# Pairs 10 to 12 rounded on ScalarE again, with a new order of steps on every engine

### Which function is being tuned?

```
x = x + _layernorm(attention(_layernorm(x)))        # 32 query heads of 16 over 8 key heads, rotary, masked
x = x + _layernorm(base_and_experts(_layernorm(x))) # x @ base_W.T + top-2 of 28 LoRA experts of rank 8
x = x + _layernorm(taylor_and_ffn(_layernorm(x)))   # 6 orders of a Taylor sum + silu(x@g.T)*(x@u.T)@d.T, 1248 wide
x = x + _layernorm(gated_ffn(_layernorm(x)))        # silu(x1)*x2 @ w3.T + b3, 512 wide
```

### Which lines change?

GpSimd casts only pairs 7 to 9; ScalarE casts 10 to 12. ORDER is replaced as a whole; the work in it is the same. Below are the head of the list and the lines with w.10 to w.12. In the head, ScalarE's steps were `bias.0 norm.0 w.0 xhi.0 w.0.1 bias.0.1 w.1 evac.0 w.1.1 w.2 w.2.1` and are `bias.0 norm.0 bias.0.1 move.0 xhi.0 w.0 w.0.1 w.1 w.1.1 w.2 w.2.1 evac.0`; `evac` is the copy of the values out of PSUM, `xhi` and `xlo` the parts of the transposed x, `stats.1` the second tile's mean and variance.

```diff
-HI_ON_POOL = range(7, 13)
+HI_ON_POOL = range(7, 10)
...
-stats.0 warm.0 warm.1 bias.0 norm.0 warm.2 warm.3 warm.4 w.0 warm.5 xhi.0 w.0.1 xlo.0 bias.0.1 stats.1 warm.6
-w.1 warm.7 warm.8 evac.0 w.1.1 w.2 warm.9 warm.10 w.2.1 move.0 w.3 w.3.1 norm.1 w.4 w.4.1 xhi.1 lntr.0 warm.11
-ropek.0 w.5 warm.12 rope.0 warm.13 xlo.1 move.1 qhi.0 kv.0 warm.20 qlo.0 max.0 kkeep.0 warm.21 max.1 ropek.1
-max.2 plo.0 warm.22 w.5.1 qkeep.0 warm.23 max.3 warm.14 rope.1 kv.0.1 plo.1 qkeep.0.1 max.4 kv.0.2 kv.0.3 plo.2
...
-exp.12 w.10 exp.13 max.14 scores.9 probt.7 qkeep.1.3 scores.10 probt.8 orders.0 qtr.1.2 pv.6 w.10.1 bstat.0
-phi.11 pv.7 scores.11 max.15 qtr.1.3 cen.0 w.11 probt.9 ctxtr.0 exp.14 probt.10 scores.12 phi.12 plo.11 dense.0
-w.11.1 back.0 scores.13 plo.12 exp.15 w.12 dense.0.1 dense.0.2 xlo.0.1 scores.14 dense.0.3 pv.8 max.16 w.12.1
...
+warm.0 stats.0 bias.0 warm.1 norm.0 bias.0.1 xlo.0 warm.2 warm.3 stats.1 warm.4 warm.5 move.0 warm.6 xhi.0 w.0
+warm.7 warm.8 w.0.1 warm.9 w.1 warm.10 warm.11 w.1.1 w.2 w.2.1 evac.0 w.3 norm.1 w.3.1 ropek.0 rope.0 w.4 w.4.1
+xhi.1 lntr.0 warm.12 warm.13 kkeep.0 warm.20 warm.21 kv.0 warm.22 qhi.0 xlo.1 w.5 qlo.0 w.5.1 warm.23 w.6 max.0
+max.1 ropek.1 qkeep.0 warm.14 qkeep.0.1 w.6.1 qkeep.0.2 warm.15 max.2 evac.1 warm.16 exp.0 exp.1 warm.17 warm.18
...
+exp.8 ctx.3 plo.5 max.8 pv.0 phi.7 ctx.5 probt.1 qkeep.1.1 w.10 scores.4 plo.6 max.9 exp.9 plo.7 scores.5 phi.8
+max.10 probt.2 ctx.7 probt.3 pv.1 scores.6 exp.10 qtr.1 cmul.7 max.11 w.10.1 exp.11 plo.8 max.12 chi.0 phi.9
+probt.4 scores.7 w.11 pv.2 qtr.1.1 pv.3 probt.5 probt.6 scores.8 w.11.1 max.13 qkeep.1.2 exp.12 pv.4 clo.0
...
+plo.11 probt.8 qtr.1.2 exp.14 pv.7 w.12 phi.12 scores.11 exp.15 qtr.1.3 probt.9 back.0 scores.12 w.12.1 xhi.0.1
```

More of the change, by code:

```diff
@@ L69 @@
 ORDER = """
-stats.0 warm.0 warm.1 bias.0 norm.0 warm.2 warm.3 warm.4 w.0 warm.5 xhi.0 w.0.1 xlo.0 bias.0.1 stats.1 warm.6
-w.1 warm.7 warm.8 evac.0 w.1.1 w.2 warm.9 warm.10 w.2.1 move.0 w.3 w.3.1 norm.1 w.4 w.4.1 xhi.1 lntr.0 warm.11
-ropek.0 w.5 warm.12 rope.0 warm.13 xlo.1 move.1 qhi.0 kv.0 warm.20 qlo.0 max.0 kkeep.0 warm.21 max.1 ropek.1
-max.2 plo.0 warm.22 w.5.1 qkeep.0 warm.23 max.3 warm.14 rope.1 kv.0.1 plo.1 qkeep.0.1 max.4 kv.0.2 kv.0.3 plo.2
-w.6 max.5 w.6.1 warm.15 evac.1 warm.16 qkeep.0.2 exp.0 q.0 exp.1 phi.0 qlo.1 q.0.1 q.0.2 qkeep.0.3 q.0.3 warm.17
@@ L75 @@
[L75 to L79, removed]
@@ L80 @@
-scores.7 clo.0 w.9.1 chi.0 probt.5 max.12 pv.3 qtr.1.1 pv.4 max.13 exp.11 probt.6 phi.10 scores.8 pv.5 plo.10
-exp.12 w.10 exp.13 max.14 scores.9 probt.7 qkeep.1.3 scores.10 probt.8 orders.0 qtr.1.2 pv.6 w.10.1 bstat.0
-phi.11 pv.7 scores.11 max.15 qtr.1.3 cen.0 w.11 probt.9 ctxtr.0 exp.14 probt.10 scores.12 phi.12 plo.11 dense.0
-w.11.1 back.0 scores.13 plo.12 exp.15 w.12 dense.0.1 dense.0.2 xlo.0.1 scores.14 dense.0.3 pv.8 max.16 w.12.1
-xhi.0.1 probt.11 scores.15 phi.13 w.13 pv.9 probt.12 phi.14 scores.16 lntr.0.1 exp.16 plo.13 probt.13 pv.10
@@ new lines @@
+warm.7 warm.8 w.0.1 warm.9 w.1 warm.10 warm.11 w.1.1 w.2 w.2.1 evac.0 w.3 norm.1 w.3.1 ropek.0 rope.0 w.4 w.4.1
+xhi.1 lntr.0 warm.12 warm.13 kkeep.0 warm.20 warm.21 kv.0 warm.22 qhi.0 xlo.1 w.5 qlo.0 w.5.1 warm.23 w.6 max.0
+max.1 ropek.1 qkeep.0 warm.14 qkeep.0.1 w.6.1 qkeep.0.2 warm.15 max.2 evac.1 warm.16 exp.0 exp.1 warm.17 warm.18
+w.7 w.7.1 phi.0 kv.0.1 plo.0 warm.19 qkeep.0.3 kkeep.1 exp.2 max.3 kv.0.2 rope.1 kv.0.3 w.8 exp.3 q.0 q.0.1
+w.8.1 w.9 phi.1 qhi.1 max.4 q.0.2 cmul.1 phi.2 q.0.3 exp.4 plo.1 lntr.1 ktr.0 q.1 kv.1 kv.1.1 kv.1.2 kv.1.3
@@ new lines @@
+max.5 qlo.1 exp.5 qtr.0 plo.2 phi.3 qkeep.1 qtr.0.1 ctx.1 max.6 phi.4 exp.6 qtr.0.2 cmul.3 qtr.0.3 scores.0
+plo.3 phi.5 scores.1 w.9.1 q.1.1 q.1.2 probt.0 max.7 cmul.5 scores.2 exp.7 phi.6 ktr.1 scores.3 plo.4 q.1.3
+exp.8 ctx.3 plo.5 max.8 pv.0 phi.7 ctx.5 probt.1 qkeep.1.1 w.10 scores.4 plo.6 max.9 exp.9 plo.7 scores.5 phi.8
+max.10 probt.2 ctx.7 probt.3 pv.1 scores.6 exp.10 qtr.1 cmul.7 max.11 w.10.1 exp.11 plo.8 max.12 chi.0 phi.9
+probt.4 scores.7 w.11 pv.2 qtr.1.1 pv.3 probt.5 probt.6 scores.8 w.11.1 max.13 qkeep.1.2 exp.12 pv.4 clo.0
@@ new lines @@
+phi.10 exp.13 plo.9 pv.5 scores.9 qkeep.1.3 phi.11 probt.7 plo.10 scores.10 max.14 bstat.0 pv.6 cen.0 max.15
+plo.11 probt.8 qtr.1.2 exp.14 pv.7 w.12 phi.12 scores.11 exp.15 qtr.1.3 probt.9 back.0 scores.12 w.12.1 xhi.0.1
+ctxtr.0 w.13 probt.10 scores.13 plo.12 dense.0 dense.0.1 scores.14 xlo.0.1 dense.0.2 max.16 max.17 dense.0.3
+w.14 probt.11 plo.13 phi.13 pv.8 scores.15 exp.16 probt.12 pv.9 ctx.11 pv.10 pv.11 phi.14 lntr.0.1 exp.17
+probt.13 w.14.1 plo.14 scores.16 w.15 scores.17 max.18 route.0 plo.15 max.19 hlo.0 pv.12 phi.15 max.20 probt.14
@@ new lines @@
+moeh.0 plo.16 exp.18 ctx.15 moeh.0.1 moeh.0.2 plo.17 hhi.0 scores.18 bstat.0.1 moeh.0.3 probt.15 pv.13 phi.16
+exp.19 scores.19 pv.14 base.0 cmul.11 phi.17 base.0.1 max.21 base.0.2 moet.0 scores.20 probt.16 probt.17 w.15.1
+base.0.3 max.22 exp.20 phi.18 cen.0.1 pv.15 cmul.15 w.16 exp.21 phi.19 orders.0 plo.18 back.0.1 moed.0 scores.21
+probt.18 pv.16 scores.22 probt.19 w.16.1 probt.20 plo.19 xlo.0.2 max.23 xhi.0.2 plo.20 exp.22 phi.20 pv.17
+lntr.0.2 pv.18 phi.21 exp.23 scores.23 plo.21 probt.21 tayin.0 tayin.0.1 tayin.0.2 tayin.0.3 phi.22 probt.22
@@ new lines @@
+w.17 pv.19 g.0 phi.23 probt.23 g.0.1 g.0.2 pv.20 w.17.1 pv.21 chi.1 g.0.3 u.0 move.1 cmul.19 hhi.0.1 powers.0
+plo.22 pv.22 pv.23 plo.23 u.0.1 ctxtr.1 ctx.19 tayt.0 ctx.23 dense.1 clo.1 dense.1.1 dense.1.2 silu.0 dense.1.3
+hlo.0.1 cmul.23 tayd.0 bstat.1 tayd.0.1 cen.1 tayd.0.2 w.18 xhi.1.1 tayt.0.1 w.18.1 u.0.2 hhi.0.2 back.1
+lntr.1.1 xlo.1.1 tayd.0.3 w.19 u.0.3 moeh.1 hlo.0.2 w.19.1 w.20 moeh.1.1 moeh.1.2 moeh.1.3 base.1 htr.0 tayd.0.4
+w.20.1 base.1.1 hmul.0 moet.1 base.1.2 route.1 hhi.1 base.1.3 tayd.0.5 moed.1 tayd.0.6 g.0.4 hlo.1 g.0.5 g.0.6
@@ new lines @@
+lntr.1.2 w.21 w.21.1 d.0 d.0.1 u.0.4 bstat.1.1 w.22 w.22.1 hhi.0.3 tayin.1 cen.1.1 tayin.1.1 tayin.1.2 tayin.1.3
+g.1 back.1.1 d.0.2 g.1.1 w.23 w.23.1 xhi.1.2 u.0.5 tayt.1 g.0.7 g.1.2 u.0.6 hhi.1.1 w.24 silu.0.1 u.0.7 w.24.1
+d.0.3 tayt.1.1 tayd.1 hlo.0.3 g.1.3 tayd.1.1 xlo.1.2 tayd.1.2 w.25 powers.1 hhi.1.2 htr.0.1 tayd.1.3 hlo.1.1
+hmul.0.1 hhi.0.4 u.1 w.25.1 u.1.1 silu.1 u.1.2 tayd.1.4 hlo.1.2 u.1.3 tayd.1.5 w.26 w.26.1 w.27 tayd.1.6 w.27.1
+u.1.4 d.0.4 u.1.5 hlo.0.4 g.1.4 g.0.8 w.28 hmul.1 u.1.6 w.28.1 hmul.1.1 g.1.5 silu.1.1 g.1.6 w.29 w.29.1 u.1.7
@@ new lines @@
+g.0.9 w.30 g.1.7 hmul.0.2 d.0.5 w.30.1 d.0.6 u.0.8 hhi.1.3 htr.1 g.0.10 hlo.0.5 u.0.9 hlo.1.3 u.0.10 d.0.7
+u.0.11 bstat.0.2 g.0.11 silu.0.2 hlo.1.4 w.31 hhi.0.5 d.1 g.1.8 htr.0.2 g.1.9 u.1.8 u.1.9 d.0.8 hhi.1.4 d.1.1
+cen.0.2 d.1.2 hmul.1.2 d.0.9 d.1.3 htr.1.1 silu.1.2 w.31.1 u.1.10 w.32 u.1.11 g.1.10 back.0.2 hlo.1.5 g.1.11
+w.32.1 xlo.0.3 d.1.4 d.1.5 htr.1.2 xhi.0.3 hhi.1.5 lntr.0.3 d.1.6 bstat.1.2 d.1.7 w.33 w.33.1 g.0.12 cen.1.2
+u.0.12 xhi.1.3 d.1.8 d.1.9 u.0.13 back.1.2 xlo.1.3 move.0.1 g.0.13 silu.0.3 w.34 hmul.0.3 g.0.14 silu.1.3
@@ L109 @@
+hlo.0.6 hmul.1.3 hhi.0.6 w.34.1 u.0.14 lntr.1.3 u.0.15 g.0.15 hhi.1.6 g.1.12 g.1.13 g.1.14 g.1.15 cen.0.3 u.1.12
+htr.0.3 move.1.1 u.1.13 u.1.14 hlo.1.6 u.1.15 d.0.12 d.0.13 htr.1.3 bstat.0.3 back.0.3 d.0.14 d.0.15 bstat.1.3
+d.1.12 d.1.13 d.1.14 cen.1.3 back.1.3 d.1.15
 """
```

### What does the profiler show before the change?

The page is one execution under the profiler, slowest core; times in us unless marked ns, Lnnn a source line. Parts: engine busy times, 40 slices in busy tenths (PEclk is TensorE's granted clock), DMA queues, the critical chain, the costliest instruction groups (busy, mean ns, idle before and its releaser), DMA issues.

```text
span 169.9 us, 2846 instructions; the slowest of 8 cores (167.0 to 169.9 us)
## 1 busy us (share of the span) xinstructions
PE 152.7 (90%) x976; PEld 122.7 (72%) x976; DVE 106.3 (63%) x247; ACT 103.5 (61%) x216; POOL 110.3 (65%) x119
## 2 busy tenths in 40 slices
PE   6759999769997999699989999999999999999970
PEld 5447786658775978487768778888897888878750
DVE  5257955999998999999346552832101445474653
ACT  3474999999997887985146946056309177043311
POOL 8619889975697995479147999054956884950011
PEclk9996999999999999999999999999999999999998
DMA  3894556642123232089400565403371740000003
GB/s 113 215 327 155 168 218 180 176 130 92 38 62 123 52 115 84 5 259 348 138 0 20 188 204 183 150 0 123 123 224 32 225 141 0 2 0 4 0 0 123
DMA packets 6354, 20.14 MB, mean 119 GB/s; under 512 B 706, under 2 KB 1090, under 8 KB 6340
## 3 DMA queue, kind: packets, MB, share of 16 engines
q1 hardware_dynamic: 6340, 19.96, 36.8%
HBM read 19.43 MB, written 0.52 MB: 117 GB/s over the span
## 4 chain that ended last, share of the span: by engine, by line
PE 62%; ACT 14%; DVE 13%; DMA 4%; issue 3%; SPq 1%; POOL 1%; DVEq 0%; ACTq 0%
PE bank L334 32%; PE bank L962 10%; PE bank L342 8%; PE bank L955 7%; ACT probs L522 5%; DMA weights_raw<-w 4%; ACT weights_hi_lo L477 2%; ACT probs_hi L530 2%; DVE minus_max L680 2%; DVE bn_stats L622 2%; DVE probs_lo L685 2%; ACT qT L513 2%; DVE weights_hi_lo L618 1%; DVE x L724 1%; ACT kT_two_heads L507 1%
## 5 line engine op out<-in xcount | busy, mean ns | idle before, releaser
L419 POOL TENSOR_TENSOR weights_hi_lo<-weights_raw,weights_hi_lo 128x512 fp32r<-128x512 f32 x63 | 80.0, 1289 | 18.8 <-ACT weights_hi_lo L477 17.8
L334 PE MATMUL bank<-weights_hi_lo,xT_hi_lo 128*128 128x512 f32 (+1 forms) x336 | 76.2, 364 | 2.5 <-ACT xT_hi_lo L481 2.1
L334 PEld LDWEIGHTS bank<-weights_hi_lo,xT_hi_lo 128*128 128x128 f32 x336 | 55.3, 191 | 14.0 <-ACT xT_hi_lo L481 3.0
L477 ACT ACTIVATE weights_hi_lo<-weights_raw 128x512 fp32r<-128x512 f32 x57 | 33.3, 625 | 11.8 <-PE bank L955 5.1
L522 ACT ACTIVATE probs<-bank,minus_max 128x128 f32<-128x128 f32 (+1 forms) x64 | 23.1, 465 | 0.8 <-DVE minus_max L680 0.7
L762 DVE TENSOR_TENSOR hT_hi_lo<-bank,hT_hi_lo 128x512 fp32r<-128x512 f32 (+3 forms) x14 | 8.2, 594 | 21.4 <-ACT hT_hi_lo L556 20.4
L962 PE MATMUL bank<-weights_hi_lo,hT_hi_lo 128*128 128x512 f32 x72 | 19.9, 400 | 0.0
L406 POOL TENSOR_TENSOR back_rstd<-back_mean_var,minus_half 128x1 f32<-128x1 f32 x8 | 4.4, 550 | 22.4 <-DVE back_mean_var L624 20.1
L680 DVE TENSOR_REDUCE minus_max<-bank 128x2 f32<-128x512 f32 (+1 forms) x24 | 16.3, 683 | 4.1 <-PE bank L892 4.1
L955 PE MATMUL bank<-weights_hi_lo,hT_hi_lo 128*128 128x512 f32 (+1 forms) x66 | 17.4, 397 | 0.0
L342 PE MATMUL bank<-constants_f,probs 128*128 128x128 f32 x96 | 14.8, 276 | 2.1 <-DVE probs_lo L685 1.9
(11 more groups left out here) (112 smaller groups left out, 208.8 us busy)
## 6 DMA issues: line engine op xcount, KB each, us to landing
weights_raw<-w SPq DMA_DIRECT2D x33, 512.0 KB, 4.4
weights_raw<-w SPq DMA_DIRECT2D x3, 256.0 KB, 7.3
x<-x SPq DMA_DIRECT2D x2, 256.0 KB, 5.4
late_rows<-rows SPq DMA_DIRECT2D x1, 512.0 KB, 4.8
out<-x SPq DMA_DIRECT2D x2, 256.0 KB, 2.1
constants_f<-cf SPq DMA_DIRECT2D x1, 147.5 KB, 3.2
constants_bf<-cb SPq DMA_DIRECT2D x1, 64.0 KB, 9.0
local_point<-rows SPq DMA_DIRECT2D x1, 64.0 KB, 3.9
```

The lines of the kernel that those rows point to most:

```text
L334: ins = pe.matmul(bank, xT[t][:, a, k * P:(k + 1) * P], weight(name, k, b, per_pair), start=n == 0 and x == 0, stop=final and n == 3 and x ...
L419: pool.tensor_tensor(lo, full, hi.bitcast(F32), ALU.subtract).then_inc(w_lo, 1)
L477: act.activation(hi, full, ACT.Copy).then_inc(w_hi, 1)
```

### How fast was the old version?

| what | value |
|---|---|
| time, median of 3 | 171.02 us (170.29 to 172.03) |
| profiled execution | 171.66 us, span of the slowest core 169.9 us |
| TensorE matmul | 152.7 us, 90% of the span |
| VectorE / ScalarE / GpSimd | 63% / 61% / 65% |
| casts to high parts on ScalarE (L477) | 57 of 625 ns, 33.3 us |
| casts to high parts on GpSimd (L416) | 12 of 612 ns |
| low parts on GpSimd (L419) | 63 of 1289 ns, 80.0 us |
| chain that ended last | PE 62%, ACT 14%, DVE 13%, DMA 4% |

### What was expected?

The prediction took the opening's order and ScalarE in attention to decide the change, with TensorE busy without a gap from about 90 us. Sum: 171.0 - 2.5 (opening) + 0.7 (casts) = 169.2 us, range 167.0 to 171.6.

### What happened to the run time?

Run time went up by 2.4%.

The changed kernel takes 174.66 us (median, 174.04 to 176.63) where the kernel before takes 170.66 us in the same runs: a ratio of 1.0241, interval 1.0132 to 1.035. It is slower, by 4.0 us of the medians. The profiled execution took 174.04 us, with spans of the cores from 169.3 to 172.2 us. Medians and ratios in this document leave out executions in the chip's slower state; a ratio compares means, so it can differ by some tenths of a per cent from that of the medians.

What follows compares the result with a forecast made beforehand.

Steps and rivals of the forecast that it cites:

- The opening was credited with 2.5 us: Opening: casts of pairs 0 to 2 ahead of the value copy start the query parts sooner than 22.53; 2.5 us gained.
- the 19.5 forecast: Opening: casts end near 12.8, low parts near 15.2, rotation of 3.9 us follows; query parts could start at 19.5.
- The casts were charged 0.7 us: Attention: ScalarE gets six casts back, 3.75 us, but has 2.13 us free in 50 to 60; 0.7 us charged.
- Nothing was to move once attention is over: After attention: TensorE is busy without a gap from about 90 us and its work is left alone; no change.
- GpSimd's saving lies off the path: GpSimd: 12 casts of 0.61 us become 6; the saving lies off the path and counts for nothing.
- The strongest way to the other side, 172.8 us: ScalarE full through all attention, whole 3.75 us paid, opening gains only 2 us: 172.8 us; slower by over 1% given 0.13.

### Why was the prediction wrong?

The main cause, outright: the changed kernel loses 2.4% by three costs that add. Rounding pairs 10 to 12 on ScalarE while it is full costs 1.6 us of attention; two more function-table loads, one of them on the path, cost 1.4 us between attention and the experts of tile 2; and pair 17's weights cost 1.3 to 1.7 us at the end of attention on half of the cores in the profiled execution. Their transfer is held in the queue behind the late rows, a transfer of bias rows that waits for the last scores; in both orders their cast stands on ScalarE ahead of the last high part of the probabilities, but in the new one ScalarE is ready for it 4.0 us after the late rows are issued instead of 5.8, and waits up to 3.4 us instead of 1.9. Another 0.8 us of attention stays with the new order of steps, about what the opening gives back. With all three taken out (the casts on GpSimd, the late rows' transfer behind pair 17's, and Silu in place of the routing's exp, which gives other expert weights and so only measures the cost) and the new order kept the kernel took 169.79 us, where the kernel before took 171.5 us on the same chip (ratio 0.9917); with the changed kernel the ratio is 1.0241. As medians of the cores the changed kernel gains 0.9 us in the opening and loses 2.4, 0.4 and 1.35 us behind it, 3.3 us in all; the median span grew by 3.6 us, from 167.2 to 170.8.

- **The opening was credited with 2.5 us (mis-sized).** The new order moves the casts ahead of the value copy, and on the slowest core the query parts do start at 19.42 us, close to the 19.5 forecast; that is in part luck, as the forecast's own terms, low parts to 15.2 us and then 3.9 us of rotation, add to 19.1. But the 22.53 us that it was set against was read from the slowest core's page, and on that core alone pair 0's first cast came at 9.31 us (6.45 to 7.69 on the other seven). The median core started its query parts at 19.73 us before and at 19.03 after: 0.7 us, and 0.9 us up to the first exp. The credit is not empty on a late core: with the old opening one or more cores started between 20.85 and 22.53 us in each of three profiled executions, with the new one none later than 20.39 in five. A core that is late in its opening can set the time, so there the new order gains more than the median shows.
- **The casts were charged 0.7 us, since ScalarE has 2.13 us free from 50 to 60 us (mis-sized).** They cost 1.6 us in the new order (37.34 to 35.75 us when GpSimd took them back) and 1.9 us in the old one (34.95 to 36.83). Free time ten microseconds later does not take in work that the order puts where the engine is full: four of the six casts start between 41 and 47 us, a stretch (40 to 50 us) in which ScalarE was busy for 8.80 of 10 us before on core 0, and 9.75 on the later core 2, and is for 10.00 after. The remaining 0.8 us of that stretch belong to the new order of steps; which step was not tried.
- **Nothing was to move once attention is over (wrong).** The forecast took an equal amount of work for equal time, with the stretch from 110 to 120 us as its evidence, and did not look at the new order there for a change of ScalarE's function; the loss lies at 94 to 98 us. Tile 1's Silu now precedes tile 2's routing exp, the table is loaded three times behind attention instead of once, and TensorE waits 1.24 us for the experts. With Silu in place of that exp the stretch from the last context product to those experts fell from 15.89 to 14.47 us.
- **The held transfer was not seen.** The transfers were not read beyond the opening, though ScalarE in the kernel before already waited for pair 17 on every core, 0.56 us on the slowest and up to 1.86 us on another. With the late rows behind pair 17 the tail of attention took 18.7 us on every core, where it had taken up to 20.4, and the changed kernel 172.55 us (ratio to the kernel before 1.0155, where it was 1.0241); the old order gained 0.9 us by the same edit (ratio 0.995).
- **That GpSimd's saving lies off the path held:** giving it the six casts back made the changed kernel faster, 173.38 us instead of 174.66. From the experts of tile 2 to the end, too, the forecast held: 73.85 us before and 73.82 after.
- **The strongest way to the other side, 172.8 us,** charged the casts' whole 3.75 us; about half of that came, and the rest of the loss came from places that it did not name.

### What carries over to other kernels?

Read an opening on all cores, and if possible in more than one execution, before a gain in it is sized: the slowest core's page shows the landing times of that core in that execution. When an order of steps is replaced, walk each in-order engine's new list for two things that a sum of durations does not show: a change of ScalarE's function table between neighbours, and a step that waits for a transfer ahead of one that the path needs, with how soon the engine now gets to it. Work moved to an engine that is full in that stretch is paid there, here with about half of its duration, however idle the engine is on average.

### What did the runs show of the hardware?

- A switch of ScalarE's table to Exp, with the one back to Silu off the path, cost 1.42 us of path, little more than one load of 1.28 us: the cast ahead of it ended at 94.82, the load ran from 94.84 and the exp started at 96.13. The Trainium skill, "ScalarE: Activation LUTs", section "What ACT_TABLE_LOAD costs", adds a drain of about 1380 ns to each switch; these rows do not show it, and they decide.
- How long a held transfer takes differs from core to core and from one execution to the next. In the profiled execution of the changed kernel the wait for pair 17 cost time on cores 0, 2, 5 and 6 and not on 1, 3, 4 and 7; from issue (71.40 us on core 0, 71.02 on core 1) to cast it took 7.07 us on core 0 and 4.76 us on core 1. That is one core of each of the pairs 0-1, 2-3, 4-5 and 6-7, but the pattern did not hold: with Silu in place of the routing's exp, and with the casts back on GpSimd, the same wait lengthened the tail on both cores of the pair 2-3 (19.9 and 19.7 us, then 20.3 and 20.8 us, against 18.7). The Trainium skill, "HBM Reference", section "Specifications (TRN2)", says that the two cores of a pair share the bandwidth; no run here separated the pairs, so whether this sets the wait stays open.
